# Norms to ScalarE, additions to GpSimd, and the identity off the float16 blocks, in two stages of a graph network

**Profiler page.** How to read it: one execution, slowest core, us unless ns; L and a number is a source line. 1 busy time by engine, 2 the same in 40 slices (tenths; PEclk the granted TensorE clock), 3 DMA queues, 4 the chain that set the end, 5 groups by cost and what they waited for, 6 DMA issues and landing times.

```text
span 4267.3 us, 68479 instructions
## 1 busy us (share of the span) xinstructions
PE 3218.4 (75%) x19874; PEld 2621.2 (61%) x19874; DVE 2219.3 (52%) x9829; ACT 1973.3 (46%) x2929; POOL 2238.3 (52%) x1830
## 2 busy tenths in 40 slices
PE   4666667644454466676899419998999999999999
PEld 3455555433333355565687317887777788888888
DVE  6766666544444599998211001266444444444444
ACT  2222222211111255555899419964444455555555
POOL 3777777777777888888888888811000000000000
PEclk6555555555555599998999759999999999999999
DMA  4899997444444599995999549964776788888897
GB/s 132 287 310 310 302 314 220 109 109 106 100 107 108 131 233 235 232 235 118 222 240 264 112 64 255 260 193 151 218 221 205 218 264 255 252 263 253 273 295 245
DMA packets 874024, 898.42 MB, mean 211 GB/s; under 512 B 186010, under 2 KB 807169, under 8 KB 873664
## 3 DMA queue, kind: packets, MB, share of 16 engines
q1 hardware_dynamic: 700656, 785.25, 59.4%
q0 software_dynamic: 168464, 107.01, 15.4%
q10 hardware_dynamic: 4544, 1.77, 0.2%
HBM read 699.91 MB, written 193.86 MB: 209 GB/s over the span
## 4 chain that ended last, share of the span: by engine, by line
PE 40%; POOL 30%; issue 13%; DVE 12%; DMA 4%; ACT 1%; SPq 0%; DVEq 0%; POOLq 0%; ACTq 0%
PE ps L1191 27%; POOL adj L792 22%; POOL rows L784 8%; PE ps L1096 5%; PE ps L1078 3%; DMA adj<-scattering 3%; DVE same L1456 2%; DVE pre L1492 1%; DMA pieces<-adj 1%; DVE scaled L1496 1%; DVE wide L1808 1%; PE ps L1259 1%; PE ps L1264 1%; ACT wide L977 1%; PE ps L1187 1%
## 5 line engine op out<-in xcount | busy, mean ns | idle before, releaser
L1191 PE MATMUL ps<-wide,tab 128*128 128x512 f32 (+2 forms) x7644 | 1730.1, 383 | 50.7 <-DVE wide L1808 42.1
L1191 PEld LDWEIGHTS ps<-wide,tab 128*128 128x128 f32 x7644 | 1373.7, 189 | 355.4 <-DVE wide L1808 63.0
L977 ACT CAST wide<-pieces 128x1536 fp32r<-128x1536 f16 (+5 forms) x1026 | 1245.8, 1258 | 743.6 <-PE ps L1191 553.5
L792 POOL DMA_INDIRECT adj<-scattering x832 | 1310.1, 1575 | 253.7 <-issue 243.7
L784 POOL DMA_INDIRECT rows<-table,src_of x880 | 843.6, 959 | 319.3 <-issue 260.0
L1808 DVE CAST wide<-pieces 128x1024 fp32r<-128x1024 f16 (+3 forms) x604 | 397.0, 663 | 577.0 <-PE ps L1191 573.8
L1096 PE MATMUL ps<-dst_mlp,onehot_t 128*128 x2640 | 364.5, 232 | 142.1 <-DVE pre L1492 92.5
L824 POOL DMA_DIRECT2D out<-scattering x13 | 9.8, 754 | 838.3 <-DVE scattering L1773 838.3
L1096 PEld LDWEIGHTS ps<-dst_mlp,onehot_t 128*128 128x128 bf16 x2640 | 274.9, 104 | 221.8 <-issue 163.5
L1456 DVE SCALAR_TENSOR_TENSOR same<-ps,key,first_weight 128x128 bf16<-128x128 f32 x832 | 284.9, 344 | 228.3 <-PE ps L1078 227.9
L908 ACT ACTIVATE onehot<-plain,norm 128x128 f32<-128x128 bf16 x880 | 280.9, 390 | 227.0 <-DVE norm L1562 227.0
(11 more groups left out here) (262 smaller groups left out, 3542.1 us busy)
## 6 DMA issues: line engine op xcount, KB each, us to landing
pieces<-adj SPq DMA_DIRECT2D x550, 640.0 KB, 5.3
pieces<-adj SPq DMA_DIRECT2D x121, 512.0 KB, 4.8
h_rows<-rows SPq DMA_DIRECT2D x220, 256.0 KB
rows<-h_rows SPq DMA_DIRECT2D x220, 256.0 KB
onehot_list<-onehot_b SPq DMA_DIRECT2D x220, 128.0 KB, 2.8
low_row<-low_list SPq DMA_DIRECT2D x220, 128.0 KB
plain<-onehot_list SPq DMA_DIRECT2D x220, 128.0 KB
pieces<-adj SPq DMA_DIRECT2D x54, 480.0 KB, 4.6
```

The source lines that it names most:

```text
L792: nc.gpsimd.indirect_dma_start(out=adj[:, :], out_offset=bass.IndirectOffsetOnAxis(ap=place[:, k:k + 1], axis=0), in_=count16[:, k:k + 1], ...
L977: nc.scalar.copy(to, of).then_inc(cast_act, 1)
L1191: last = nc.tensor.matmul(ps_sum[SUMMED[u] % 2][:, 0:b * P], tab[q % 2][:, c, half, :], of, start=(c == u0 and half == 0), stop=(kind == " ...
```

**Timings so far.**

| what | us |
|---|---|
| median of three runs (range) | 4262.63 (4259.69 to 4265.24) |
| the profiled execution | 4269.07 |
| its span in the profile | 4267.3 |
| TensorE, VectorE, ScalarE, GpSimd busy over the span | 3218.4, 2219.3, 1973.3, 2238.3 |
| from 2830 to 2930 us (message tails): TensorE, VectorE, ScalarE, GpSimd busy | 86.14, 87.70, 55.84, 18.15 of 100 |
| from 2930 to 3340 us (update stage): the same | 381.01, 195.50, 188.57, 19.75 of 410 |
| granted TensorE clock in these two stretches | 0.97, 0.99 |
| start of the same stretch of sums in two consecutive update groups | 3120.41 and 3152.33 |
| GpSimd's stores of x in the message tails, three in a row | 2867.65, 2875.92, 2884.19 |

**Reference program.**

```python
h = jnp.maximum(_layernorm(x, axis=-1), 0.0); x = x + L0(h)   # weights per edge from an MLP
h = jnp.maximum(_layernorm(x, axis=-1), 0.0); x = x + L1(h)   # two GCN layers, 256 hidden
h = jnp.maximum(_layernorm(x, axis=-1), 0.0); x = x + L2(h)
h = jnp.maximum(_layernorm(x, axis=-1), 0.0); x = x + L3(h)   # three GCN layers

def L2(nodes):                                # nodes is h
    m = relu(nodes @ Wm1 + bm1) @ Wm2 + bm2
    agg = segment_sum(m[src], dst)
    upd = relu(concatenate([nodes, agg], -1) @ Wn1 + bn1) @ Wn2 + bn2
    return nodes + upd
```

**Change tried.** The norm becomes one ScalarE activation per block (scale and shift per row, with ReLU), from small values that VectorE prepares. In the message stage GpSimd adds the kept rows and a bias to x before it stores x. The kept rows are held as their transposes, as the message MLP reads them, so the update stage doesn't transpose them again. The identity is subtracted by VectorE from the float16 blocks on the diagonal, in place of a product with the negative identity.

```diff
@@ -174,16 +174,22 @@
         up = min(at_work(u, up), ends[1]) if up else None
     if KINDS[q] == "message":
         TURN.setdefault(turn, []).append(k)
+    if q < 2:
+        AUX.setdefault(aux, []).append(k)
     if q < 3:
-        AUX.setdefault(aux, []).append(k)
         UP.setdefault(up, []).append(k)
     DOWN.setdefault(down, []).append(k)
-    steps = {"gcn1": 2, "message": 2, "update": 4, "gcn3": 2, "last": 1}[KINDS[q]]
+    steps = {"gcn1": 2, "message": 2, "update": 5, "gcn3": 2, "last": 1}[KINDS[q]]
     for n in range(steps):
         TAKE.setdefault(min(down + (0 if close else n), len(SUBS)), []).append((k, n))
 for at in (TURN, AUX, UP, DOWN, TAKE):
     order = sum((at[t] for t in sorted(at)), [])
     assert order == sorted(order)
+OWN = {n: len([m for m in range(n) if UNITS[PIECES[m][0]][0] == 2 and UNITS[PIECES[m][0]][4] == "whole"
+                and PIECES[m][1] < GROUP[UNITS[PIECES[m][0]][1]][1] and PIECES[m][2] > GROUP[UNITS[PIECES[m][0]][1]][0]])
+       for n, (u, p0, p1) in enumerate(PIECES)
+       if UNITS[u][0] == 2 and UNITS[u][4] == "whole" and p0 < GROUP[UNITS[u][1]][1] and p1 > GROUP[UNITS[u][1]][0]}
+PIECE_FIRST = {n: min(t for t in range(len(SUBS)) if SUBS[t][3] == n) for n in OWN}
...
@@ -596,6 +605,8 @@
             if n is not None:
                 p0, p1 = PIECES[n][1:]
                 eng.wait_ge(piece_in[n % AR], 16 * (n // AR + 1))
+                if n in OWN:
+                    eng.wait_ge(own_off, OWN[n] + 1)
                 of = pieces[:, n % AR, 0:b * (p1 - p0) * P].rearrange("p (b c j) -> p b c j", b=b, j=P)[:, :, c0 - p0:c1 - p0, :]
                 if b == 1:
                     return to.rearrange("p b c j -> p (b c j)"), of.rearrange("p b c j -> p (b c j)")
...
@@ -815,9 +829,17 @@
             def store_x(n):
                 q, g, w0, w1, kind = place_of(X_USES[n])
                 if q == 1:
+                    x_now = x_rows[:, n % XR, 0:w1 - w0, :]
+                    pool.wait_ge(sourced, n + 1)
+                    nc.gpsimd.tensor_tensor(x_now, x_now, source[:, 0:w1 - w0, :], ALU.add).then_inc(h_added, 1)
+                    pool.wait_ge(h_added, 2 * n + 1)
+                    nc.gpsimd.tensor_tensor(x_now, x_now, b_row["L2_gnn_bn2"][:, :].unsqueeze(1).to_broadcast([P, w1 - w0, D]), ALU.add
+                                            ).then_inc(h_added, 1)
+                    pool.wait_ge(h_added, 2 * n + 2)
+                elif q == 2:
                     pool.wait_ge(sourced, n + 1)
                 else:
-                    pool.wait_ge(x_new, n - GS + 1)
+                    pool.wait_ge(x_new, n - 2 * GS + 1)
                 to = out if q == LAYERS - 1 else x_list
...
+            def normalize(k):
+                q, g, w0, w1, kind = place_of(k)
+                n = X_USES.index(k)
+                act.wait_ge(scales_set, n + 1)
+                if kind == "message":
+                    act.wait_ge(aux_set, k)
+                    after(act, h_added, 2 * n)
+                else:
+                    act.wait_ge(tabled, k)
+                to = source if kind == "message" else work
+                for b in range(w1 - w0):
+                    last = nc.scalar.activation(to[:, b, :], x_rows[:, n % XR, b, :], ACT.Relu, bias=shift_d[:, b:b + 1], scale=rstd_d[:, b:b + 1])
+                last.then_inc(sourced, 1)
+
             def copy_aux(k):
                 q, g, w0, w1, kind = place_of(k)
                 of = ps_aux[:, 0:w1 - w0, :].rearrange("p b d -> p (b d)")
-                to = other_t[:, 0:(w1 - w0) * P]
                 act.wait_ge(aux_set, k + 1)
-                if k > 0:
-                    if place_of(k - 1)[-1] == "gcn1":
-                        act.wait_ge(reduced, SUMMED[DONE[k - 1]])
-                    else:
-                        act.wait_ge(upped, k)
                 if kind == "message":
-                    nc.scalar.activation(to, of, ACT.Relu).then_inc(other_set, 1)
-                    act.wait_ge(sourced, k - GS + 1)
-                    nc.scalar.activation(acc[:, w0:w1, :], source[:, 0:w1 - w0, :], ACT.Relu).then_inc(acc_set, 1)
+                    nc.scalar.copy(acc_t(w0, w1), of).then_inc(other_set, 1)
                 else:
-                    nc.scalar.copy(to, of).then_inc(other_set, 1)
+                    after(act, reduced, SUMMED[DONE[k - 1]] if k > 0 else 0)
+                    nc.scalar.copy(other_t[:, 0:(w1 - w0) * P], of).then_inc(other_set, 1)
 
             def relu_hidden(k):
                 q, g, w0, w1, kind = place_of(k)
...
@@ -980,6 +1009,8 @@
                 widen(t)
             for t in range(len(SUBS) + 1):
                 widen(t + LEAD)
+                for k in TURN.get(t - 2, ()):
+                    normalize(k)
                 for k in AUX.get(t - 1, ()):
                     copy_aux(k)
                 for k in UP.get(t - 1, ()):
@@ -989,6 +1020,8 @@
                 for k, step in TAKE.get(t - 1, ()):
                     if step == 2:
                         take_root()
+                    elif step == 3:
+                        normalize(k)
 
...
@@ -1196,12 +1229,6 @@
             def add_spare(u):
                 q, g, w0, w1, kind = place_of(NUMBER[u])
                 to = ps_sum[SUMMED[u] % 2]
-                if kind == "update":
-                    pe.wait_ge(neg_set, 1)
-                    for w in range(w0, w1):
-                        for half in range(HALVES):
-                            nc.tensor.matmul(to[:, (w - w0) * P:(w - w0 + 1) * P], tab[q % 2][:, w, half, :], neg_ident[:, :],
-                                             start=False, stop=False)
                 pe.wait_ge(spare_set, spares(u))
                 pe.wait_ge(slotted, NUMBER[u] + 1)
...
@@ -1222,10 +1249,8 @@
                 after(pe, other_set, k)
                 if kind == "message":
                     pe.wait_ge(sourced, k - GS + 1)
-                elif kind == "update":
-                    pe.wait_ge(acc_set, ORDER[1].index(g) + 1)
                 for w in range(w0, w1):
-                    of = {"gcn1": dinv[:, 1, w:w + 1].to_broadcast([P, P]), "message": source[:, w - w0, :], "update": acc[:, w, :]}[kind]
+                    of = source[:, w - w0, :] if kind == "message" else dinv[:, 1, w:w + 1].to_broadcast([P, P])
                     last = nc.tensor.transpose(ps_aux[:, w - w0, :], of, ident[:, :])
                 last.then_inc(aux_set, 1)
...
@@ -1234,18 +1259,20 @@
                 one = LAYER[q]
                 if kind != "message":
                     pe.wait_ge(reduced, SUMMED[DONE[k]])
-                if kind != "gcn1":
+                if kind == "message":
                     pe.wait_ge(other_set, k + 1)
+                elif kind == "update":
+                    pe.wait_ge(other_set, GS + ORDER[1].index(g) + 1)
                 after(pe, hidden_set, k)
                 n = (w1 - w0) * P
                 for half in range(2):
                     cols = slice(half * P, (half + 1) * P)
                     if kind == "update":
-                        nc.tensor.matmul(ps_up[:, half, 0:n], one["up"][:, 0, cols], other_t[:, 0:n], start=True, stop=False)
+                        nc.tensor.matmul(ps_up[:, half, 0:n], one["up"][:, 0, cols], acc_t(w0, w1), start=True, stop=False)
                         last = nc.tensor.matmul(ps_up[:, half, 0:n], one["up"][:, 1, cols], source_t[:, 0:n], start=False, stop=True)
                     else:
-                        of = source_t if kind == "gcn1" else other_t
-                        last = nc.tensor.matmul(ps_up[:, half, 0:n], one["up"][:, cols], of[:, 0:n], start=True, stop=True)
+                        of = source_t[:, 0:n] if kind == "gcn1" else acc_t(w0, w1)
+                        last = nc.tensor.matmul(ps_up[:, half, 0:n], one["up"][:, cols], of, start=True, stop=True)
                 last.then_inc(upped, 1)
...
@@ -1623,9 +1650,11 @@
 
             nc.vector.memset(rstd_d[:, :], 1.0)
             link(nc.vector.memset(slots[:, :].bitcast(f32), 0.0))
-            nc.vector.tensor_scalar(neg_ident[:, :], ident[:, :], -1.0, None, ALU.mult).then_inc(neg_set, 1)
-
-            def measure(at, many):
+            nc.vector.tensor_copy(own[:, :], ident[:, :]).then_inc(own_set, 1)
+            dve.wait_ge(own_set, 1)
+
+            def measure(k, at, many):
+                after(dve, sourced, X_USES.index(k))
                 for b in range(many):
                     last = nc.vector.bn_stats(stats_d[:, b, :], at[:, b, :])
...
@@ -1634,13 +1663,25 @@
                 link(last)
                 nc.vector.tensor_scalar(rstd_d[:, 0:many], moments_d[:, 0:many, 1], EPS, None, ALU.add).then_inc(d_var, 1)
 
-            def normalize(at, into, many):
+            def set_scales(k):
+                q, g, w0, w1, kind = place_of(k)
+                many = w1 - w0
                 roots[0] += 1
                 dve.wait_ge(d_root, roots[0])
```

(55 more changed lines are left out.)

**After the run.** New time over old: 0.9922, so faster.

The changed kernel takes 4227.05 us, median of four runs (4225.0 to 4233.55), against 4261.16 us before (4259.38 to 4265.24, four runs beside it). The ratio is 0.9922 with a 95% interval from 0.9906 to 0.9938: 34 us less, with 26 to 40 us in the interval. The profiled execution took 4226.57 us, its span is 4224.8 us.

What follows compares the result with a forecast made beforehand. The prediction took TensorE to bound the update stage and VectorE the message stage. 35 us won in the first less 8 us lost in the second made 27 us less: 4235 us, between 4217 and 4254 us.

Steps and rivals of the forecast that it cites:

- TensorE limits the update stage, and what leaves its stream is won: Update stage: taking the kept rows' transposes and identity products out of TensorE's stream saves 0.60 + 1.00 us a group.
- Late casts of VectorE cost TensorE time, and part of that is won: Update stage: TensorE waits for casts VectorE gives late; moving work off VectorE wins about 1.3 us a group.
- The sum for the stage: Update stage: 1.6 us of TensorE work plus 1.3 us of waits, 2.9 us a group, times 12.25, 35 us less.
- The message stage pays back: Message stage: VectorE is the limit, additions nearly use up GpSimd's 2.7 us slack; loss 0.6 us a group, 8 us.
- The way to the other side: Message stage: x's load-to-store path becomes the limit, costing 4 us a group or more, 52 us; about 4280 us.

**Why the prediction was right.**

The change makes the kernel faster by 34 us, from 4261.2 to 4227.1 us, because the update stage is 39.5 us shorter (423.1 to 383.6 us in the traces), while the message stage is 6.5 us longer. The main cause is the norm's move from VectorE's queue, where casts that feed TensorE stood behind it, to ScalarE: with the norm of the update stage alone put back on VectorE the kernel took 4251.4 us, 24.3 us more, and the update stage was 22.3 us longer. TensorE's idle time in that stage fell from 28.5 to 10.9 us with the change, and with this one part put back it was 28.0 us again. The rest of the gain is mostly work that left TensorE's own stream: it is busy 21.9 us less in the stage, some of it by the granted clock, which is 1.00 where it was 0.99.

**TensorE limits the update stage, and what leaves its stream is won (right).** The prediction counted 1.00 us a group for the products with the identity. With these products alone put back the kernel took 4239.6 us, 12.5 us more (9.2 us in the traced update stage), although VectorE was freed of the subtractions. The transposes of the kept rows, counted at 0.60 us a group, were not put back alone.

**Late casts of VectorE cost TensorE time, and part of that is won (right).** In ten groups TensorE waited 19.8 us for VectorE's casts before and 8.5 us for ScalarE's after: 1.1 us a group, near the 1.3 us forecast. TensorE's removed work is 1.60 us, so the sum is 2.7 us a group, as measured (31.9 to 29.2 us). The prediction had read one late cast a group, of 1.24 us; there were two, of 2.0 us together. So the change won somewhat over half of these waits. The prediction held ScalarE's casts to have less slack than VectorE's, and ScalarE's casts do come late now. But on VectorE the norm, the scaling and the split of the table stood in one row of 3.04 us ahead of a cast, and TensorE waited 2.02 us for it in the kernel with the norm put back; on ScalarE the norm with the scaling takes 1.66 us, ahead of one cast, and TensorE waited 0.80 us.

**The clock (not counted).** The norm put back cost 1.7 us a group, of which 1.35 us are waits. The rest is the granted clock: in two of nine groups it fell right after the wait, and 34 products took 9.6 us in place of 8.0. Over the whole stage, 17.1 of the 22.3 us were idle time of TensorE, and 5.2 us went to as many products at a granted clock of 0.98 in place of 1.00.

**The prices of the parts.** From the kernel before to the changed one there is a way in three steps, each with a trace of its update stage. Turned kept rows and additions on GpSimd: 423.1 to 412.9 us, 10.2 us. The norm to ScalarE: to 392.8 us, 20.1 us. The identity off TensorE: to 383.6 us, 9.2 us. In the other order the norm is worth 22.3 us and the identity 7.0 us, so their parts overlap by 2 us. How the 10.2 us divide stays open: the additions on VectorE in place of none cost 9.4 us, but the turned kept rows were not undone alone.

**The sum for the stage (35 us forecast, 39.5 us measured).** Twelve and a quarter groups at the forecast 2.9 us made 35 us, 15.9 of them waits and 19.6 work of TensorE; measured over the stage, TensorE idled 17.5 us less and was busy 21.9 us less. Nine inner groups won 24.6 us, somewhat less than forecast. The other 14.9 us, 12.9 of them behind these nine groups, lie in the first and the last groups and the passage to the next pass, where 9.4 us were forecast (3.25 groups at 2.9 us). So the term that was too small is the price of a full group carried over to the ends. Behind the nine groups TensorE waited 8.3 us for casts before and 1.8 us after, and the granted clock was 0.97 before and 1.00 after. Its waits there in us, times, longest us, first before (3281 to 3381.8 us), then after (3250 to 3338 us):

```profile
PE ps L1191 <- DVE wide L1808: 8.1, 6, 2.1
PE ps L1191 <- ACT wide L977: 0.2, 1, 0.2
```

```profile
PE ps L1224 <- DVE wide L1845: 1.0, 2, 0.8
PE ps L1224 <- ACT wide L1006: 0.8, 1, 0.8
```

**The message stage pays back (8 us forecast, 6.5 us measured; the size came out by luck).** The prediction charged 0.6 us to every group: it held VectorE to be the limit there, with GpSimd's slack nearly used up by the additions. Before, VectorE was indeed busy 7.62 us of the 8.27 us of a steady group. But a steady group takes 8.3 us after the change, as long as before, and without the additions on GpSimd it still takes 8.3 us. What holds it after the change is a loop between ScalarE and TensorE: up product (first layer of the message MLP), hidden (its ReLU), cast, norm, transpose, down (second layer), and the next up product 8.31 us later. The change itself put the norm into this loop. So relieving VectorE there won nothing. With the norm ahead of its cast the loop kept its length, 8.32 us, since the casts then stood before the copy that the up product needs.

The loss lies in the first and the last groups: from the second to the sixth group's transposes of sums the stage takes 5.2 us more (30.2 to 35.4 us), from the sixth to the eleventh 0.3 us less, from there to the thirteenth 1.6 us more. In the first of these stretches TensorE idles 3.5 us more, and its granted clock is 0.90 where it was 0.94; in the last the clock is 0.90 where it was 1.00. Without the additions the stage was 3.4 us shorter than in the changed kernel, with the norm ahead of its cast 4.6 us, both at these ends.

**The way to the other side (did not come).** The load, norm, additions and store of x would have had to cost 4 us a group in the message stage. GpSimd's two additions took 1.35 and 1.26 us, near the 1.2 us estimated, and GpSimd waited another 1.16 us for the norm before them.

What stays open: which part of the message stage's loss is due to the additions, which to the norm and which to the clock. Each of the first two taken away alone gave back 3.4 and 4.6 us of the 6.5. Measured from the products that open the stage's pass to those that open the next, the stage took 134.2 us before and 141.9 after; there the two gave back 7.7 and 6.2 us of 7.8, but kernels with the same message stage differ by up to 4.5 us. Both were not taken away together.

**What to carry to other kernels.**

Where one engine's stream sets a stage, look at which queue the casts that feed it stand in: what a tail costs there is read from the row that it puts ahead of a cast, not from the engine's busy share. Here both engines were busy for about half of the stage before, and the move still paid, since it cut one row of 3.04 us. Before counting on a relieved engine, follow the loop once around through all engines, with the moved work in its new place: in the message stage the new loop came within 0.1 us of the old, and freeing VectorE won nothing. Price the first and last groups of a stage by themselves; here they held over a third of the gain, with about a quarter of the groups. And look at the granted clock of a stretch that waits: here the norm put back on VectorE cost idle time and, in two of nine groups, a lower clock after it.

**What the runs showed of the hardware.**

In these traces an addition on GpSimd holds up a VectorE operation with two inputs in SBUF for nearly its whole length. In the kernel with the norm ahead of its cast:

```profile
2873.97 1.27 POOL L836 TENSOR_TENSOR scattering<-scattering,b_L_gnn_bn 128x512 f32<-128x512 f32 x1
2873.99 1.80 DVE L1758 TENSOR_TENSOR work<-work,b_L_gnn_b 128x512 f32<-128x512 f32 x1
```

The VectorE operation takes 0.69 us beside an idle GpSimd (in the kernel without additions, for the same operation) and 1.80 us here; it ends 0.55 us after GpSimd's addition. The operation before it, which reads one input from PSUM, takes its usual 0.68 us beside the other addition. A page of the Trainium skill, "GPSIMD Engine Reference", section "1. Specifications", says that GpSimd shares its SBUF interfaces with VectorE and names VectorE instructions with two SBUF inputs among those in contention; the trace agrees, with 1.1 us of the 1.27 us addition added.

It goes the other way too. In the changed kernel such a VectorE operation came first by 0.09 us:

```profile
2870.59 0.69 DVE L1758 TENSOR_TENSOR work<-work,b_L_gnn_b 128x512 f32<-128x512 f32 x1
2870.68 1.73 POOL L836 TENSOR_TENSOR scattering<-scattering,b_L_gnn_bn 128x512 f32<-128x512 f32 x1
2871.32 1.64 DVE L1760 SCALAR_TENSOR_TENSOR scattering<-work,scattering 128x512 f32<-128x512 f32 x1
```

VectorE's operation keeps its 0.69 us, the addition takes 1.73 us in place of 1.27, and VectorE's next operation, again with two inputs in SBUF, takes 1.64 us and ends 0.55 us after the addition. These 0.95 to 1.1 us a group stayed off the loop that set the time of a steady group: without the additions it took 8.3 us as well.
